# Reordering source copies and the exponential in the attention stage of a gated cross-attention and MoE kernel

**Profile.** The page is one execution under the profiler, slowest core; times in us unless marked ns, Lnnn a source line. Parts: engine busy times, 40 slices in busy tenths (PEclk is TensorE's granted clock), DMA queues, the critical chain, the costliest instruction groups (busy, mean ns, idle before and its releaser), DMA issues. The chain is left out here.

```text
span 1086.9 us, 26888 instructions
## 1 busy us (share of the span) xinstructions
PE 1042.9 (96%) x11645; PEld 855.3 (79%) x11645; DVE 638.4 (59%) x1546; ACT 572.4 (53%) x862; POOL 173.4 (16%) x174
## 2 busy tenths in 40 slices
PE   5999999999999999999779899999999999999997
PEld 4677777777777777777568788888888999999996
DVE  5666674656556456564456643434457667676663
ACT  4576667776667677667542212121125555555552
POOL 1111101111101111111232220000011312233211
PEclk9999999999999999999679999999999999999999
DMA  7200000000000000000131120101138778777762
GB/s 248 71 30 29 29 29 30 6 26 30 30 29 30 14 18 29 29 2 2 44 107 52 53 68 20 39 20 39 47 113 255 232 217 229 233 227 227 217 201 76
DMA packets 62182, 93.15 MB, mean 86 GB/s; under 512 B 5388, under 2 KB 43276, under 8 KB 62058
## 3 DMA queue, kind: packets, MB, share of 16 engines
q1 hardware_dynamic: 53554, 74.90, 22.5%
q0 software_dynamic: 5664, 13.18, 4.0%
q10 hardware_dynamic: 2840, 3.29, 1.0%
HBM read 82.24 MB, written 10.29 MB: 85 GB/s over the span
## 5 line engine op out<-in xcount | busy, mean ns | idle before, releaser
L397 PE MATMUL bank<-arena_f32r 128*128 128x512 f32 (+2 forms) x1344 | 352.2, 406 | 12.2 <-DVE arena_f32r L726 12.0
L397 PEld LDWEIGHTS bank<-arena_f32r 128*128 128x128 f32 (+2 forms) x1344 | 231.2, 181 | 74.5 <-DVE arena_f32r L683 12.6
L606 ACT ACTIVATE probs<-score_banks 128x1600 f32<-128x1600 f32 x96 | 144.8, 1508 | 66.7 <-PE score_banks L430 66.7
L1175 ACT ACTIVATE hT_hi<-arena_f 128x224 fp32r<-128x224 f32 (+1 forms) x96 | 42.2, 440 | 166.2 <-DVE arena_f L1182 161.5
L769 POOL TENSOR_TENSOR k_pack<-normed,k_pack 128x512 f16<-128x512 f32 (+1 forms) x48 | 55.9, 1165 | 430.7 <-ACT k_pack L588 430.7
L445 PE MATMUL bank<-probs,values 128*17 128x100 f32 (+1 forms) x3072 | 87.2, 255 | 8.6 <-ACT probs L606 8.6
L1157 PE MATMUL bank<-arena_f32r 128*128 128x224 f32 (+1 forms) x672 | 93.5, 298 | 0.8 <-DVE heads_out L784 0.8
L1157 PEld LDWEIGHTS bank<-arena_f32r 128*128 128x128 f32 x672 | 91.1, 193 | 2.4 <-DVE heads_out L784 1.2
L445 PEld LDWEIGHTS bank<-probs,values 128*17 128x17 f32 (+1 forms) x3072 | 64.2, 99 | 34.3 <-issue 17.4
L740 DVE TENSOR_REDUCE sumsq<-arena_f 128x32 f32<-128x512 f32 (+1 forms) x64 | 43.9, 686 | 78.0 <-ACT arena_f L558 78.0
L1182 DVE TENSOR_TENSOR arena_f<-bank,arena_f 128x224 f32<-128x224 f32 (+1 forms) x96 | 43.1, 449 | 76.5 <-PE bank L1157 76.5
(11 more groups left out here) (174 smaller groups left out, 1864.8 us busy)
## 6 DMA issues: line engine op xcount, KB each, us to landing
arena_f<-L_ffn_w_gate_up SPq DMA_DIRECT2D x32, 512.0 KB
w_raw<-L_ffn_w_gate_up SPq DMA_DIRECT2D x32, 512.0 KB
arena_f<-ctx SPq DMA_DIRECT2D x15, 722.0 KB, 4.2
w_raw<-L_ffn_w_down SPq DMA_DIRECT2D x16, 512.0 KB
arena_f<-L_ffn_w_down SPq DMA_DIRECT2D x16, 512.0 KB
gated_rows<-arena_f POOLq DMA_DIRECT2D x16, 200.0 KB, 2.8
x_rows<-x_all ACTq DMA_DIRECT2D x4, 800.0 KB
x_all<-x SPq DMA_DIRECT2D x3, 800.0 KB
```

Source lines behind the costliest of these rows:

```text
L397: product = PE.matmul(bank[0:rows, :], k.srcT[PLACE[t] % 2][a][:, j, 0:rows], weight, start=(m == 0), stop=(m == 11))
L606: A.activation(k.probs[n % 2][:], k.score_banks[:, :, 0:GH * k.N].rearrange("p j (r n) -> p j r n", r=GH), ACT.Exp, scale=float(HD) ** -0. ...
L1175: A.activation(k.hT[it % 2][0][:, j, 0:width], k.hidden[j][:, 0:width], ACT.Copy).then_inc(r.h_high, 1)
```

**Starting point.**

| what | value |
|---|---|
| time, median of 3 (lowest to highest) | 1088.92 us (1088.87 to 1090.28) |
| profiled execution: its time, its span | 1088.87 us, 1086.9 us |
| TensorE busy (granted clock 0.983) | 1042.9 us, 96% |
| VectorE, ScalarE, GpSimd busy | 638.4, 572.4, 173.4 us |
| TensorE busy in 100 to 200, 200 to 300, 300 to 400, 400 to 500 us | 98.72, 98.33, 98.71, 98.82 us |
| TensorE idle before its first matmul | 12.0 us, until the subtraction L726 |

**Task.**

```python
def _L0_xattn_ref(x, context, Wq, Wk, Wv):
    q = x @ Wq.T; k_raw = context @ Wk.T; v_raw = context @ Wv.T
    ...
    q = _rmsnorm(q); k = _rmsnorm(k)
    scores = jnp.einsum('bhnd,bhmd->bhnm', q, k) * scale
    attn = jax.nn.softmax(scores, axis=-1)
    out = jnp.einsum('bhnm,bhmd->bhnd', attn, v)
    ...
x = x + jnp.tanh(g_xattn[0]) * _L0_xattn_ref(_layernorm(x, axis=-1), ctx_2048, Wq, Wk, Wv)
x = x + jnp.tanh(g_ffn[0]) * _L0_ffn_ref(_layernorm(x, axis=-1), ...)
```

**Patch.** The first source of a batch is copied one slot later (-7 to -6). The high copies of the sources on ScalarE are issued behind the exp of their slot and not ahead of it, in the loop over batches, and the low parts on VectorE behind the layer norm steps and the output steps of their slot. The third key tile is scaled at slot 29 and not 31 (its high copy moves from 32 to 30). x comes in as rows 0, 1 to 3, ... and not 0 to 1, 2 to 3, ..., and the layer norm of the second part begins at slot -14 and not -2.

```diff
-SRC_SLOTS = (-7, 0, 8, 13)
+SRC_SLOTS = (-6, 0, 8, 13)
...
-PACK_SLOTS = (18, 21, 31, 22)
+PACK_SLOTS = (18, 21, 29, 22)
 PACK_T_SLOTS = ((23,), (31,), (35,), (27, 29))
...
-X_PARTS = ((0, 2), (2, 4), (4, 8), (8, 12), (12, 16))
-X_SLOTS = (None, -2, 22, 46, 70)
+X_PARTS = ((0, 1), (1, 4), (4, 8), (8, 12), (12, 16))
+X_SLOTS = (None, -14, 22, 46, 70)
...
@@ def act_attention(k):
-        for b, j in preparing(k, s):
-            for p in range(4):
-                if j == SRC_SLOTS[p] + 1:
-                    act_source_high(k, A, w, b, TILE[p])
         if unit_at(k, s):
             act_exp(k, A, w, s)
...
         for b, j in preparing(k, s):
+            for p in range(4):
+                if j == SRC_SLOTS[p] + 1:
+                    act_source_high(k, A, w, b, TILE[p])
             for n in range(7):
...
@@ def dve_attention(k):
-        for b, j in preparing(k, s):
-            for p in range(4):
-                if j == SRC_SLOTS[p] + 2:
-                    dve_source_low(k, V, w, b, TILE[p])
         for c in range(len(X_PARTS)):
...
         for b, j in preparing(k, s):
+            for p in range(4):
+                if j == SRC_SLOTS[p] + 2:
+                    dve_source_low(k, V, w, b, TILE[p])
             if j == SRC_SLOTS[2] - 2:
                 dve_normalise_x(k, V, w, b)
```

**Effect.** Slower: a run takes 0.76% more time than it did.

| what | before | after |
|---|---|---|
| time, median (lowest to highest) | 1089.6 us (1088.87 to 1090.53), 4 runs | 1098.0 us (1097.09 to 1098.6), 4 runs |
| ratio to the kernel before | | 1.0076, 95% interval 1.0058 to 1.0094 |
| profiled execution: its time, its span | 1088.87 us, 1086.9 us | 1097.27 us, 1095.3 us |
| TensorE busy in the whole span (granted clock) | 1042.9 us (0.983) | 1042.9 us (0.983) |
| TensorE busy in 200 to 300 us | 98.33 us | 97.50 us |

The kernel is slower by 8.4 us, or 0.8%. TensorE does the same work in the same busy time, so all of it is waiting.

What follows compares the result with a forecast made beforehand. TensorE was taken to set the pace of attention, busy 98 to 99%. The terms summed as 1088.9 + 6 (steady batches) + 1 (start) = 1096; forecast 1095.5 us, range 1085 to 1100, slower 0.67.

Steps and rivals of the forecast that it cites:

- the 0.38 us wait for the exponentials: Attention, TensorE, each batch: the exp starts some 0.5 us earlier ahead of the source copy, removing this wait; 5 us gained.
- the 8.6 us: Attention: TensorE's remaining idle time from 100 to 500 us is one wait per batch for the exponentials, totalled over the kernel.
- A new wait of about 0.85 us at the turn of the second key tile: Attention, each batch: late source copy delays subtraction, rms, scale, pack and qT copies; TensorE wants bank at 204.7, gets it near 205.6.
- Net 0.5 us per batch, 6 us in all: Attention: new wait of about 0.85 us less the 0.38 us gained, over 13 batches about 6 us lost.
- The start, 0.7 us gained at the first matmul and 1.9 lost at the first q turn, net about 1 us lost: Start: less bn_stats work brings the first matmul forward; three second-part rows ahead of the scales lengthen the 2.30 us q-turn wait.
- The counter-case of 1084.5 us: Pack copy comes in time, no new wait at the transposition; only 5 us of exponential waits go; chance of faster 0.2.

**Why the prediction was right in its main step and wrong in some sizes.**

The prediction was 1095.5 us, 6.6 us slower. The change made the kernel 8.4 us slower (1089.6 to 1098.0 us, ratio 1.0076). The main cause is an interaction of two of its parts. With the source copies behind the exp alone, the kernel took 1080.08 us against 1089.13, 9 us faster; with the third key tile's scale two slots earlier alone it took 1090.14 us, 1 us slower; with both (x as before) it took 1095.34 us, 14 us more than the two effects added up. One part makes VectorE's rms steps and its scale of the third key tile 1.4 to 1.7 us late; the other puts ScalarE's pack copy, which waits for that scale, ahead of its qT copy (the turned queries out of bank 0), for which TensorE waits first. ScalarE idles 1.33 us for the scale, and TensorE waits about 0.8 us in each of 14 batches. Two repairs, each at one link of that chain, take it away: with only the qT copy put ahead of the pack copy on ScalarE the changed kernel took 1083.89 us (1089.13 before), and with only one source's low part put behind the rms steps on VectorE it took 1084.31 us (1088.86 before). In both the period of a batch fell from 32.78 to 31.8 us. Had either order been harmless, its repair would have done nothing. The two repaired kernels are even faster than the kernel before, since the wait for the exponentials stays away.

Point by point:

- **TensorE bounds attention, and with the exp ahead of the source copy the 0.38 us wait for the exponentials goes, 13 x 0.38 = 5 us: right, but too small.** The wait went in the 13 batches that it was counted for (4.6 us in all); the rest of the 8.6 us, which the prediction also called a wait of every batch, was three waits of 4.0 us at the end of attention, and they stayed. The order change freed 0.61 us per batch, not 0.38 (32.43 to 31.82 us): 0.18 us more stood ahead of the turn of the first key tile, where VectorE's output step was late behind a source's low part (that this step is the cause was read and not tried). The table of waits left it out, and so did the prediction. The kernel with the order change alone gained 9 us, about 1 of them at the start and nearly all the rest in the steady part, where the prediction put 5 us on the exponentials.
- **A new wait of about 0.85 us at the turn of the second key tile: right.** It measured 0.81 us in the batch shown, in the place and through the chain that was named: exp, source copy, subtraction, rms, scale, pack copy, qT copy. By the period it costs 32.78 - 31.82 = 0.96 us.
- **Net 0.5 us per batch, 6 us in all: right in sign, a little large.** It was 0.35 us per batch and 5.1 us from the first scores to the last batch: gain (0.61) and cost (0.96) were both larger than thought, and their errors of 0.23 and 0.11 us in part cancelled.
- **The start, 0.7 us gained at the first matmul and 1.9 lost at the first q turn, net about 1 us lost: the sum (1.1 us) was right by luck, its terms were not.** The first matmul came 1.65 us earlier and not 0.7 (2.4 to 2.6 us earlier in the three other kernels that take in x in the new parts), because the smaller first load of x also landed sooner: the first layer norm step started at 4.48 us and not 6.42. The wait of 2.30 us at the first q turn did not grow by 1.9; it fell to 1.63, and waits of 2.23 us for a source's low part and 2.65 us at the turn of the second key tile came beside it. The second is the main cause again, in the first batch: with the qT copy put first it is gone. Both are also 1 to 1.6 us longer for the new parts of x: with the old ones in the changed kernel they are 1.17 and 1.02 us. Against the larger loss by waits stood 1.6 us of TensorE's clock (last section), for which the prediction had no term either.
- **The last batch: the step that was missing.** The prediction had no term for it; it cost 2.1 us. The scale's earlier slot put the last pack's low part ahead of the expert stage's constants on GpSimd, which then started at 535.46 and not 525.95 us (3.4 us later when the 6.2 us already lost are taken off), and the router load behind them came late. With the constants moved back ahead of it, the stage took 19.0 us and not 21.3 (19.2 before), and the kernel 1095.68 us.
- **The counter-case of 1084.5 us:** it supposed that the pack copy comes in time, so that only the 5 us for the exponentials are gained. The two repairs, which make that true or harmless, came to 1083.89 and 1084.31 us. That the number fits so well is in part luck: they gained 0.61 us per batch and not 0.38, and kept losses that the counter-case did not have, such as a wait of 1.9 or 2.9 us for the router load (1.2 before).

That one engine's queue holds what stands behind a waiting instruction is what these traces show on ScalarE (1.33 us idle ahead of the pack copy, the ready qT copy behind it), on VectorE (1.72 us ahead of the subtraction) and on GpSimd (6.06 us ahead of the last pack's low part, the constants behind it). The Trainium skill says of VectorE, in "DVE: scalar operands, raw-bit mode, write accounting and state across instructions", section "Flops that outlive an instruction", that its queue "is one in-order queue". The trace agrees: the rms steps started only behind the subtraction that waited.

Still open: whether the 0.18 us are all the output step's on VectorE; and how much of the whole time the new parts of x cost. Taking them back out of the change brought the first scores forward by 2.0 us, while against the kernel before the start had lost only 1.1; in the kernel with the order change alone the first scores came 1.1 us earlier than before (45.5 and not 46.6 us), and there too the clock had stayed up.

**What to carry to other kernels.**

A reordering that takes a short wait away can move a long instruction ahead of something else: follow the displaced one through every in-order queue behind it until it meets either slack or the bottleneck, and do so at the first and last rounds too, where other work stands in the queues. Two moves that are good or harmless alone can share one slack; where an instruction that waits for a late result is issued ahead of a ready one, the two have to be judged together, and putting the ready one first (here 14 us, 1098.0 to 1083.9) is worth trying before either is undone. When waits are counted from a table, compare periods as well: the table missed 0.2 of 0.6 us per batch. And when an effect of 1 or 2 us at the start is read from one trace, look at the clock first.

**What the hardware showed that was not expected.**

In the kernel before, TensorE's granted clock fell to 0.50 (the lower level, 1.2 GHz) from about 40.5 to 43.5 us, behind the idle stretch of 2.30 us at the first q turn, and seven matmuls took 3.24 us. After the change the clock stayed at 1.00 (2.4 GHz) over the same stretch, although TensorE had idled 2.23 and 1.63 us, and the same seven took 1.84 us:

```profile
36.00:48.00 12.00, 9.70 (x86) 7.08 (x86) 7.26 (x20) 7.68 (x14) 2.84 (x3) 0.86 0.02 5
```

```profile
36.00:48.00 12.00, 7.72 (x78) 5.54 (x80) 9.64 (x32) 7.13 (x13) 3.43 (x3) 1.00 0.16 41
```

(Stretches of before and after: TensorE, its weight loads, VectorE, ScalarE, GpSimd busy, granted clock, DMA share, GB/s.) From the first q turn to the turn of the second key tile, which no wait interrupts, the kernel before took 5.66 us, and the kernel with the qT copy put first 4.09 us at full clock. So about 1.6 us of the start's balance is the clock's and hides a larger loss by waits. In that other kernel the clock fell too, but earlier, from about 36 to 39 us, behind 2.29 us of idle. It is not the same in each execution: the changed kernel with only GpSimd's constants moved has the same instructions at the start and the same idle 2.23 us, and there the clock fell to 0.50, and the 11 matmuls behind it took 4.38 us and not 2.81. The Trainium skill, "TensorE: Matmul & The Clock Gate", Part 1, says that the clock follows how busy TensorE has recently been; these rows agree that it fell only behind idle stretches, but an idle stretch of 2.65 us at 44 us left it at 1.00, and one of 2.23 us did both.
